# Joined changes around a two-layer transformer kernel: keys through memory, quantisation two steps ahead, a new order table, and products without a reader on TensorE

## The chip, the cores and the metric

The kernel runs as one launch on one core of a Trainium2 chip. The metric is device time in microseconds (us), the median of several executions. Engines are named as in the profile: PE is TensorE's matmul, PEld its weight load, DVE is VectorE, ACT is ScalarE, POOL is GpSimd, SP is SyncE, which issues most transfers.

## The reference, cut to what matters

x has 16 sequences of 128 tokens of 512 numbers; ctx has the same shape. Four sublayers follow each other, each on the layer norm of the stream:

```python
x = x + _L0_xattn_ref(_layernorm(x), ctx, ctx)   # out = V @ sigmoid(Q^T K / sqrt(128)), per sequence
x = x + _L0_ffn_ref(_layernorm(x), w_cls, bias, w_gate_up, w_down)
    # 32 experts of 256 slots, top 8 of 64 choices: silu(g) * u, down, weighted sum per token
x = x + _L1_xattn_ref(_layernorm(x), ctx, ctx)   # 16 heads of 32, causal softmax
x = x + _L1_ffn_ref(_layernorm(x), w_gate_up, w_proj)
    # both weights ternary-quantised in groups of 64; silu(gate) * up, rms norm, projection
```

## The kernel before

The program has three blocks that follow one another; at the end of each block all engines meet.

**Stage A** does the first sublayer, one sequence per step (about 10 us each), and works out which token goes to which slot of which expert. TensorE turns the sequence's context, ACT halves it into `vT` (`halve_values`, L302), and vT is one operand of the products. DVE forms the routing weights (L497). SP's queue holds, in each step: two loads, a store of zero rows, the store of the routing input `xr` (L209), of the stream (L210) and of the weights (L215). In the last steps `load_first` puts the first experts' weights into the same queue.

**Stage B** does the 32 experts, one per step i: POOL gathers tokens, PE turns them and multiplies by gate and up (L891), ACT forms the gate (L817), DVE the product h (`multiply`, L947), PE multiplies by down (L907), ACT and DVE weight the two halves of y (L856, L972), and POOL adds them to `sums` in memory, two scatters per expert (L795). Woven in are 48 tiles of the *second* layer's feed-forward weights, three in two steps: ACT narrows a tile (L823 to L825), DVE quantises it in eight operations (`quantise`, L952 to L961), PE turns it (`turn_tile`, L919) into one bank `turn_bank`, ACT copies that out (`keep`, L831), SP stores it. Tile i is narrowed and quantised in step i and turned in step i+1. On each engine these come in a fixed order: DVE does the tiles of step i, then h of expert i+1, then its half of y of expert i. At the block's end POOL waits until all scatters have landed (`added`).

**stage_cd** does the last two sublayers in an order of PLACES. Sequence b has its steps at places `start(b) + offset`, pair s of hidden chunks (64 in all, 8 for each block of 2 sequences) at `FIRST + 3 s`. For a sequence: DVE adds the two sums (`combine`, L1402) and takes statistics, POOL the root (`root`, L1145), DVE normalises, PE turns context and normalised rows (`turn_inputs`, L1268), ACT keeps both (kT at L1192, qT), PE makes scores (L1294), ACT scales them (`keep_scores`, L1204), POOL masks, DVE takes maxima, ACT exponents (L1210). Then PE turns the attention (L1304), DVE copies it, PE multiplies by the context (L1312). Norm and turn again (`turn_out`), and XT is ready for the pairs: gate and up (L1328), projection (L1357). POOL also widens the second layer's weights from bf16 (CAST, L1163), three casts of 1024 columns for each of the 8 weight chunks, which SP loads two chunks ahead. On each engine the instructions stand in the order of the places.

Of the kernel before, what the change touches and what calls it, by code (L numbers as in the profile page):

```python
# [13 lines left out]
P = 128  # L14
# [21 lines left out]
def shared(nc, top, x_d, ctx_d, wcls_d, wgu_d):  # L36
# [13 lines left out]
    g.slot_token = dram("slot_token", (g.E * CAP, 1), F32)  # L50
    g.sums = [dram(f"sums_{s}", (g.B * P, g.D), F32) for s in range(2)]
# [57 lines left out]
def stage_a(nc, g, wcls_d, bias_d):  # L109
# [4 lines left out]
    with ExitStack() as st:  # L114
# [60 lines left out]
        xr_stored = sems("xr_stored")  # L175
# [19 lines left out]
        with nc.Block() as block:  # L195
            @block.sync
            def _(sp):
# [24 lines left out]

                store(0, 0)
                sp.wait_ge(zero_made, 1)
                for p, i in steps(sp):
# [5 lines left out]
                    sp.dma_start(g.sums[1][bass.ts(UNROLL * p + i, P), :], zero_rows[:]).then_inc(sums_set, 16)  # L231
                    if there(p, i + 1):
# [9 lines left out]
                for s in range(2):  # L242
                    sp.wait_ge(xr_stored[s], 16 * B // 2)
                    sp.wait_ge(weights_stored[s], 16 * B // 2)
# [44 lines left out]
            def _(act):  # L289
# [369 lines left out]
def stage_b(nc, g, wgu_d, wdn_d, fgu_d, fpr_d):  # L659
# [18 lines left out]
    TILE_NO = (0, 2, 3, 5)  # L678

    with ExitStack() as st:  # L680
# [22 lines left out]
        turn_bank = g.psum[:, 7, 0:D // 2].bitcast(BF16).rearrange("p (b n) -> p b n", n=P)  # L703
# [23 lines left out]
        class Tile:  # L727

            def __init__(self, p, i, proj):  # L730
                self.p, self.i, self.proj = p, i, proj
                self.number = TILES * (p + i // UNROLL) + TILE_NO[i % UNROLL] + proj
                self.slot = 2 + i // 2 if proj else i % 2
# [3 lines left out]
        def tiles(p, i):  # L737
            return [Tile(p, i, proj) for proj in ((0, 1) if i % 2 == 0 else (0,))] if there(p, i) else []

        with nc.Block() as block:  # L740
            @block.sync
            def _(sp):
# [8 lines left out]

                for p, i in steps(sp):
                    for t in tiles(p, i):

                        ahead = 4 if t.proj else 2
                        if there(p, i + ahead):
                            sp.wait_ge(wb_ready, t.number + 1)
                            load_tile(g, sp, p, i + ahead, t.proj)
# [4 lines left out]
                    for t in tiles(p, i - 1):  # L763
# [4 lines left out]
                for t in tiles(NROUND - 1, UNROLL - 1):  # L768
                    store(t)
# [4 lines left out]
            def _(pool):  # L774
# [32 lines left out]
                for s in range(2):  # L807
                    pool.wait_ge(added[s], 16 * NH * E // 2)

            @block.scalar  # L810
            def _(act):
# [15 lines left out]
                def keep(t):  # L827
                    act.wait_ge(q_turned, t.number + 1)
# [746 lines left out]
```

## Time and profile before

| | us |
|---|---|
| median of 3 runs (lowest to highest) | 1044.38 (1042.52 to 1045.13) |
| the profiled execution's own time | 1041.66 |
| its span in the trace | 1039.9 |
| PE busy in the span | 916.4 (88%) |
| DVE, ACT, POOL busy | 724.3, 526.9, 291.4 |
| stage A, about | 9 to 198 |
| stage B, about | 198 to 499 |
| stage_cd: first transfer, first gate product, end | 499.92, 554.26, 1039.9 |

Times in the trace count from the start of the span. A busy time is a sum over the span; which engine holds the end back is read stage by stage. PEclk in the rows is the granted clock of TensorE, 1.00 for 2.4 GHz and 0.50 for 1.2 GHz.

### The profile page before, as it was taken

How to read it: one execution, taken by the hardware profiler on the slowest of the kernel's cores; microseconds unless marked ns; L12 is line 12 of the kernel's file. 1: busy time of each engine (PE TensorE's matmuls, PEld its weight loads, DVE VectorE, ACT ScalarE, POOL GpSimd, SP SyncE). 2: the span in 40 equal slices, each digit the busy share in tenths (PEclk: the TensorE clock that was granted, in tenths of full speed). 3: DMA queues.
4: the chain of work that ended last, by engine and by line, in shares of the span. 5: the costliest groups of instructions: out<-in, count | busy, mean ns of one | idle time of the engine just before them, and what ended most of it. 6: DMA issues, size and time to landing. Idle time of an engine off the chain costs nothing.

```text
span 1039.9 us, 19248 instructions
## 1 busy us (share of the span) xinstructions
PE 916.4 (88%) x6485; PEld 768.5 (74%) x6485; DVE 724.3 (70%) x1634; ACT 526.9 (51%) x1334; POOL 291.4 (28%) x305
## 2 busy tenths in 40 slices
PE   7898985288889988895388999999999999999997
PEld 3454543277677766773287999999999999999996
DVE  4688886358886878677346777767777776777654
ACT  3545553247665666564254555445565445555222
POOL 1111111236765666554236311110111110111000
PEclk9999997599999999998557999999999999999999
DMA  3443466159998989892415102010020200200000
GB/s 118 139 136 126 131 218 241 32 152 295 308 289 265 311 245 326 273 238 53 156 61 174 41 1 82 1 57 27 1 82 1 82 1 12 71 1 22 2 21 21
DMA packets 85272, 125.17 MB, mean 120 GB/s; under 512 B 19030, under 2 KB 31382, under 8 KB 85168
## 3 DMA queue, kind: packets, MB, share of 16 engines
q1 hardware_dynamic: 70512, 113.74, 32.7%
q0 software_dynamic: 14336, 10.05, 4.9%
q8 instruction: 62, 1.02, 0.4%
q14 instruction: 42, 0.34, 0.1%
q10 hardware_dynamic: 320, 0.02, 0.0%
HBM read 108.20 MB, written 40.14 MB: 143 GB/s over the span
## 4 chain that ended last, share of the span: by engine, by line
PE 49%; ACT 1%; DVE 1%; DMA 0%; issue 0%; DVEq 0%; SPq 0%; POOL 0%; ACTq 0%
PE psum L1328 24%; PE psum L1357 12%; PE psum L1312 6%; PE psum L1304 3%; PE psum L1268 2%; PE psum L1294 2%; PE psum L1393 1%; DMA rows<-sums 0%; ACT att L1204 0%; ACT d_work L1210 0%; ACT L1210 0%; ACT XT L1220 0%; SPq L1095 0%; DVE x_rows L1495 0%; DVE XT L1456 0%
## 5 line engine op out<-in xcount | busy, mean ns | idle before, releaser
L891 PE MATMUL psum<-xT,w_gu 128*128 128x128 f32 x1216 | 145.1, 279 | 4.9 <-issue 3.3
L891 PEld LDWEIGHTS psum<-xT,w_gu 128*128 128x128 f32 x1216 | 140.6, 194 | 8.9 <-issue 8.6
L1328 PE MATMUL psum<-XT,w_gate 128*128 128x256 f32 x1024 | 136.8, 287 | 1.5 <-DVE XT L1456 1.5
L1328 PE MATMUL psum<-XT,w_up 128*128 128x256 f32 x1024 | 136.5, 286 | 0.0
L1328 PEld LDWEIGHTS psum<-XT,w_gate 128*128 128x128 f32 x1024 | 130.6, 193 | 4.7 <-issue 1.9
L795 POOL DMA_INDIRECT sums<-y,token_of x64 | 104.6, 1634 | 88.2 <-ACT y L856 49.3
L1328 PEld LDWEIGHTS psum<-XT,w_up 128*128 128x128 f32 x1024 | 126.9, 191 | 0.0
L1226 ACT ACTIVATE d_gate<-psum 128x512 f32<-128x512 f32 x64 | 38.2, 598 | 146.7 <-PE psum L1328 146.7
L1357 PE MATMUL psum<-w_proj,d_h_lo 128*128 128x512 f32 x256 | 104.3, 408 | 0.4 <-DVE d_h_lo L1477 0.4
L1357 PE MATMUL psum<-w_proj,d_h_hi 128*128 128x512 f32 x256 | 100.4, 392 | 0.0
L1210 ACT ACTIVATE att<-att,att_neg_max 128x128 f32<-128x128 f32 x240 | 93.2, 395 | 0.0
L907 PE MATMUL psum<-w_dn,h 128*128 128x512 f32 x152 | 74.7, 621 | 13.3 <-issue 8.6
L784 POOL DMA_INDIRECT xg<-routed_input,token_of x64 | 70.4, 1100 | 55.4 <-issue 43.3
L1427 DVE COPY attT<-psum 128x512 f32<-128x512 f32 x64 | 44.2, 691 | 49.4 <-PE psum L1304 49.3
L1312 PEld LDWEIGHTS psum<-c_ctx,attT 128*128 128x128 f32 x512 | 70.0, 209 | 1.1
L1312 PE MATMUL psum<-c_ctx,attT 128*128 128x32 f32 x512 | 68.5, 281 | 0.0
L274 POOL TENSOR_TENSOR rstd<-veps,pow_half 128x1 f32<-128x1 f32 x32 | 17.8, 557 | 153.4 <-DVE veps L101 153.4
L368 PE MATMUL psum<-ctx,xn 128*128 128x512 f32 x128 | 58.7, 602 | 0.0
L377 PE MATMUL psum<-th,vT 128*128 128x512 f32 x128 | 57.6, 593 | 0.9 <-issue 0.9
L1150 POOL TENSOR_TENSOR o_rstd<-o_veps,pow_half 128x1 f32<-128x1 f32 x16 | 8.8, 549 | 173.7 <-DVE o_veps L101 173.7
L1192 ACT COPY kT<-psum 128x512 f32<-128x512 f32 x16 | 9.4, 586 | 92.5 <-PE psum L1268 88.4
L1357 PEld LDWEIGHTS psum<-w_proj,d_h_lo 128*128 128x128 f32 x256 | 48.2, 188 | 10.6 <-DVE d_h_lo L1477 0.8
(167 smaller groups left out, 1808.5 us busy)
## 6 DMA issues: line engine op xcount, KB each, us to landing
w_gu<-in_L_ffn_w_gate_up SPq DMA_DIRECT2D x32, 1024.0 KB, 9.5
w_dn<-in_L_ffn_w_down SPq DMA_DIRECT2D x32, 512.0 KB, 7.2
q_raw<-in_L_ffn_w_gate_up SPq DMA_DIRECT2D x32, 256.0 KB, 5.6
X<-in_x SPq DMA_DIRECT2D x16, 256.0 KB, 3.0
ctx<-in_ctx SPq DMA_DIRECT2D x16, 256.0 KB, 3.5
routed_input<-xr SPq DMA_DIRECT2D x16, 256.0 KB, 2.0
sums<-X SPq DMA_DIRECT2D x16, 256.0 KB, 2.4
sums<-zero_rows SPq DMA_DIRECT2D x16, 256.0 KB, 3.6
```

What stands on the lines that cost most here:

```text
L368: nc.tensor.matmul(score_bank[k % 3], xn[j % 2][:, n * P:(n + 1) * P], ctx[j % UNROLL][:], start=True, stop=True).then_inc(scores_done, 1)
L377: last = nc.tensor.matmul(out_bank, vT[j % 2][:, n, :], th[j % 2][:, n, :], start=(n == 0), stop=(n == NC - 1))
L784: pool.indirect_dma_start(out=xg[s][:, n, :], out_offset=None, in_=g.routed_input, in_offset=bass.IndirectOffsetOnAxis(ap=g.token_of[:, e ...
L795: pool.indirect_dma_start(out=g.sums[s], out_offset=bass.IndirectOffsetOnAxis(ap=g.token_of[:, e * NH + n:e * NH + n + 1], axis=0), in_=y[ ...
L891: last = nc.tensor.matmul(bank[:, f, n * P:(n + 1) * P], w_gu[j % 4][:, c, (f0 + f) * P:(f0 + f + 1) * P], xT[j % 2][:, c, n * P:(n + 1) * ...
L907: last = nc.tensor.matmul(y_bank[n], h[i % 2][:, k, n * P:(n + 1) * P], w_dn[i][:, k, :], start=(k == 0), stop=(k == NI - 1))
L1210: last = nc.scalar.activation(att[s][:, r, c, :], att[s][:, r, c, :], ACT.Exp, bias=neg_top[s][:, r, c:c + 1], accum_out=total[s][:, r, c: ...
L1226: nc.scalar.activation(gate[:], gate_bank, ACT.Tanh, scale=0.5).then_inc(tanh_done, 1)
L1312: last = nc.tensor.matmul(out_bank[s][:, r, c, :], attT[s][r % 2][:, c, :], ctx[b % CTXS][:, head * HD:(head + 1) * HD], start=True, stop= ...
L1328: last = nc.tensor.matmul(bank[:, j, :], w[:, PAIR * p + j, c, :], x[:, c, :], start=(c == 0 and k == 0), stop=(c == NC - 1 and k == 1))
L1357: last = nc.tensor.matmul(proj_bank[t], hp[:, j, t * P:(t + 1) * P], w_proj[:, PAIR * p + j, :], start=(p == 0 and j == 0 and k == 0), sto ...
L1427: nc.vector.tensor_copy(attT[s][r % 2][:], score_bank[s][1 + r % 2]).then_inc(attT_kept[s], 1)
```

## The change

1. Stage A's SP stores each vT into a new tensor `keys` in memory, 256 KB per sequence, ahead of the xr store of the sequence before it; ACT's `halve_values` waits for the store of two sequences before. stage_cd loads its keys from there into three buffers; PE no longer turns the context and ACT no longer copies kT. The scores' scale is doubled, since vT is halved.
2. Stage B narrows and quantises two steps ahead (LEAD = 2). Three tiles come before the first expert and none in the last two steps. turn_bank has two halves, so that the second tile of a step has its own. Step 0 turns three tiles. POOL no longer waits for the landed scatters at the end of the block; in stage_cd SP and ACT wait for them ahead of their loads of the sums.
3. In stage_cd the first loads are two keys and two contexts, then three rows of sums_0 on SP's queue and three of sums_1 on ACT's. The starts are 10, 14, 30, 42, ... for 10, 12, 24, 36, ..., and FIRST is 37 for 31. Combine, statistics, root and norm of sequence 2 come at FRONT = 21. The first two weight chunks are widened at places 5 to 10. ACT takes an exponent of a constant at the block's start.
4. `keep_warm` issues ident x ident products into a bank that nobody reads: 36 at the start, 2 ahead of scores(0), 8 after scores(1) once scores(0) are kept, 2 in each of seven steps, 16 after XT of sequence 0.

```diff
+                def store_keys(p, j):
+                    b = UNROLL * p + j
+                    sp.wait_ge(vt_kept, b + 1)
+                    sp.dma_start(g.keys[b].rearrange("q (c n) -> q c n", c=NC), vT[j % 2][:]).then_inc(keys_stored[j % 2], 16)
...
                     sp.dma_start(g.sums[1][bass.ts(UNROLL * p + i, P), :], zero_rows[:]).then_inc(sums_set, 16)
+                    if there(p, i + 2):
+                        store_keys(p, i + 2)
                     if there(p, i + 1):
                         store(p, i + 1)
...
                     wait_from(act, out_done, UNROLL * p + j - 1)
+                    wait_from(act, keys_stored[j % 2], 16 * (2 * p + j // 2))
                     nc.scalar.mul(vT[j % 2][:], vt_bank, 0.5).then_inc(vt_kept, 1)
...
-        turn_bank = g.psum[:, 7, 0:D // 2].bitcast(BF16).rearrange("p (b n) -> p b n", n=P)
+        turn_bank = [g.psum[:, 7, s * D // 2:(s + 1) * D // 2].bitcast(BF16).rearrange("p (b n) -> p b n", n=P) for s in range(2)]
...
+        def tiles_turned(p, i):
+            return [t for j in range(0 if (p, i) == (0, 0) else LEAD - 1, LEAD) for t in tiles(p, i + j)]
...
-                for s in range(2):
-                    pool.wait_ge(added[s], 16 * NH * E // 2)
...
-                    wait_from(pe, q_kept, t.number)
+                    wait_from(pe, q_kept, t.number - t.proj)
...
-                    for t in tiles(p, i - 1):
+                    for t in tiles_turned(p, i):
                         turn_tile(t)
...
+                for j in range(LEAD):
+                    for t in tiles(0, j):
+                        quantise(t)
                 multiply(0, 0)
                 for p, i in steps(dve):
-                    for t in tiles(p, i):
+                    for t in tiles(p, i + LEAD):
                         quantise(t)
...
-EARLY = 10
-FIRST = 31
-ROWS, CTXS, XROWS = 4, 4, 8
+EARLY = (10, 14, 30)
+FRONT = 21
+FIRST = 37
+ROWS, CTXS, KEYS, XROWS = 4, 4, 3, 8
...
                 for b in range(2):
-                    load_rows(b)
+                    load_keys(b)
                     load_ctx(b)
+                for s in range(2):
+                    sp.wait_ge(g.added[s], 16 * g.NH * E // 2)
+                for b in range(3):
+                    load_sum(sp, b, 0)
                 for q in range(2):
                     load_weights(q)
-                load_rows(2)
+                load_keys(2)
                 load_ctx(2)
...
-                    pe.wait_ge(ctx_in[b % CTXS], 16 * (b // CTXS + 1))
                     if n:
                         pe.wait_ge(attT_kept[s], RG * n)
-                    turn(keys_bank[s], ctx[b % CTXS], keys_turned[s])
                     pe.wait_ge(xn_ready[s], n + 1)
                     turn(queries_bank[s], xn, queries_turned[s])
...
+                def keep_warm(n, bank):
+                    for _ in range(n):
+                        nc.tensor.matmul(g.psum[:, bank, 0:P], g.ident[:], g.ident[:], start=True, stop=True)
+
                 pe.wait_ge(set_up, 1)
+                keep_warm(36, 7)
                 for place in PLACES:
+                    if place == EARLY[0] + 2:
+                        keep_warm(2, 7)
+                    if place == EARLY[0] + 7:
+                        pe.wait_ge(scores_kept[0], RG)
+                        keep_warm(8, 3)
+                    if EARLY[0] + 7 < place < EARLY[1] + 11:
+                        keep_warm(2, 3)
+                    if place == EARLY[1] + 15:
+                        pe.wait_ge(XT_done[0], 1)
+                        keep_warm(16, 3)
```

On DVE, the last operations of stage B: before, the fourth tile from the end (q_out_3) is followed by h of expert 31, y of expert 30, a whole tile, and y of expert 31.

```order
L961 TENSOR_TENSOR q_out_3<-q_wb_3,q_over 128x512
L947 TENSOR_TENSOR h_1<-gate_1,psum 128x512
L972 TENSOR_SCALAR y_0<-psum,b_weight 128x512
L952 TENSOR_REDUCE q_total<-q_size_1 128x8
L953 TENSOR_SCALAR q_scale<-q_total 128x8
L954 TENSOR_SCALAR q_least<-q_scale 128x8
L955 TENSOR_TENSOR q_over<-q_size_1,q_least 128x512
L956 TENSOR_TENSOR q_step<-q_over,q_scale 128x512
L957 TENSOR_TENSOR q_step<-q_step,q_sign_1 128x512
L958 TENSOR_TENSOR q_over<-q_step,q_wb_1 128x512
L961 TENSOR_TENSOR q_out_1<-q_wb_1,q_over 128x512
L972 TENSOR_SCALAR y_1<-psum,b_weight 128x512
```

Now the last tile's end stands ahead of h of expert 30, and h and y of expert 31 have nothing between them:

```order
L982 TENSOR_TENSOR q_out_1<-q_wb_1,q_over 128x512
L968 TENSOR_TENSOR h_0<-gate_0,psum 128x512
L996 TENSOR_SCALAR y_1<-psum,b_weight 128x512
L968 TENSOR_TENSOR h_1<-gate_1,psum 128x512
L996 TENSOR_SCALAR y_0<-psum,b_weight 128x512
L996 TENSOR_SCALAR y_1<-psum,b_weight 128x512
```

The three tiles of the last two steps, the one shown whole among them, have moved two steps up.

On POOL, the first instructions of stage_cd before: the roots of sequences 0 and 1 (c_rstd), the masks, then the casts of the first weights.

```order
L1145 TENSOR_TENSOR c_rstd_0<-c_veps_0,pow_half 128x1
L1145 TENSOR_TENSOR c_rstd_1<-c_veps_1,pow_half 128x1
L1155 AFFINE_SELECT d_work<-d_work 128x512 x4
L1155 AFFINE_SELECT att<-att 128x512 x4
L1163 CAST w_gate<-gu_bf_0 128x1024
L1163 CAST w_up<-gu_bf_0 128x1024
L1163 CAST w_proj<-pr_bf_0 128x1024
```

And now:

```order
L1213 CAST w_gate<-gu_bf_0 128x1024
L1213 CAST w_up<-gu_bf_0 128x1024
L1213 CAST w_proj<-pr_bf_0 128x1024
L1195 TENSOR_TENSOR c_rstd_0<-c_veps_0,pow_half 128x1
L1213 CAST w_gate<-gu_bf_1 128x1024
L1213 CAST w_up<-gu_bf_1 128x1024
L1213 CAST w_proj<-pr_bf_1 128x1024
L1195 TENSOR_TENSOR c_rstd_1<-c_veps_1,pow_half 128x1
L1205 AFFINE_SELECT d_work<-d_work 128x512 x4
```

Three casts, which wait for the first weight chunk's load, stand ahead of the root of sequence 0, and three of the second chunk ahead of that of sequence 1.

On PE, the first instructions of stage_cd before; L1268 turns context and normalised rows, L1294 is scores, L1304 and L1312 are the attention's turns and products.

```order
L1268 MATMUL psum<-ident,c_ctx_0 128x128 x4
L1268 MATMUL psum<-ident,c_xn 128x128 x4
L1268 MATMUL psum<-ident,c_ctx_1 128x128 x4
L1268 MATMUL psum<-ident,c_xn 128x128 x4
L1294 MATMUL psum<-kT,qT 128x128 x32
L1304 MATMUL psum<-ident,d_work 128x128 x8
L1312 MATMUL psum<-c_ctx_0,attT_0_0 128x32 x4
L1304 MATMUL psum<-ident,att 128x128 x4
```

And now, with the products without a reader at L1413, the turn of normalised rows at L1317, scores at L1342 and the attention's turns at L1352:

```order
L1413 MATMUL psum<-ident 128x128 x36
L1317 MATMUL psum<-ident,c_xn 128x128 x4
L1413 MATMUL psum<-ident 128x128 x2
L1342 MATMUL psum<-kT_0,qT 128x128 x16
L1317 MATMUL psum<-ident,c_xn 128x128 x4
L1342 MATMUL psum<-kT_1,qT 128x128 x16
L1413 MATMUL psum<-ident 128x128 x8
L1352 MATMUL psum<-ident,d_work 128x128 x4
L1413 MATMUL psum<-ident 128x128 x2
L1352 MATMUL psum<-ident,d_work 128x128 x4
```

The turns of the context are gone, and products of ident stand ahead of and between the sequence's own.

## Rows read from the trace of the kernel before

**Rows 1.** Windows by stage, whole program; columns in the first line shown.

```profile
core 0: us, PE busy (x) PEld busy (x) DVE busy (x) ACT busy (x) POOL busy (x), PEclk, DMA share, GB/s
...
230.00:470.00 240.00, 211.29 (x1492) 168.21 (x1492) 188.43 (x387) 150.21 (x280) 149.56 (x109) 1.00 0.93 283
...
500.00:554.30 54.30, 34.57 (x225) 31.38 (x225) 26.52 (x51) 25.20 (x90) 21.31 (x29) 0.50 0.36 121
...
576.00:1036.80 460.80, 458.23 (x3686) 432.37 (x3684) 321.52 (x543) 227.18 (x691) 61.99 (x88) 1.00 0.08 26
```

**Rows 2.** Page, the chain that ended last, by line (share of span).

```profile
PE psum L1328 24%; PE psum L1357 12%; PE psum L1312 6%; PE psum L1304 3%; PE psum L1268 2%; PE psum L1294 2%; PE psum L1393 1%; DMA rows<-sums 0%; ACT att L1204 0%; ACT d_work L1210 0%; ACT L1210 0%; ACT XT L1220 0%; SPq L1095 0%; DVE x_rows L1495 0%; DVE XT L1456 0%
```

**Rows 3.** Waits, second sublayer's body, 230 to 470: total, times, longest.

```profile
DVE y L972 <- PE psum L907: 15.3, 6, 3.1
...
PE psum L919 <- ACT q_wT L831: 10.7, 14, 0.8
```

**Rows 4.** Timeline, end of the second sublayer: start, duration, engine, line.

```profile
476.69 0.58 ACT L817 ACTIVATE gate<-psum 128x512 f32<-128x512 f32 x1
...
479.98 1.60 POOL L795 DMA_INDIRECT sums<-y,token_of  x1 [1.92 <-ACT y L856]
...
484.26 0.68 DVE L947 TENSOR_TENSOR h<-gate,psum 128x512 f32<-128x512 f32 x1
...
486.01 3.78 PE L907 MATMUL psum<-w_dn,h 128*128 128x512 f32 x4 [1.00 <-DVE y L972]
...
493.11 1.55 POOL L795 DMA_INDIRECT sums<-y,token_of  x1 [0.30 <-issue]
499.92 0.32 SPq L1095 DMA_DIRECT2D x_rows<-sums  x1
```

**Rows 5.** Timeline, the third sublayer's first sequences.

```profile
503.21 0.69 DVE L1402 TENSOR_TENSOR x_rows<-x_rows,rows 128x512 f32<-128x512 f32 x1 [3.15 <-DMA rows<-sums]
...
505.27 0.57 POOL L1145 TENSOR_TENSOR c_rstd<-c_veps,pow_half 128x1 f32<-128x1 f32 x1 [10.61 <-DVE c_veps L101]
...
511.45 2.09 PE L1294 MATMUL psum<-kT,qT 32*128 32x128 f32 x32
...
520.01 1.03 POOL L1163 CAST w_gate<-gu_bf 128x1024 fp32r<-128x1024 bf16 x1
...
524.48 1.76 PE L1312 MATMUL psum<-c_ctx,attT 128*128 128x32 f32 x8
...
545.79 1.11 PE L1268 MATMUL psum<-ident,c_xn_out 128*128 128x128 f32 x4 [1.31 <-DVE c_xn_out L106]
...
554.26 3.76 PE L1328 MATMUL psum<-XT,w_gate 128*128 128x256 f32 x16 [1.49 <-DVE XT L1456]
```

**Rows 6.** Timeline of TensorE alone, the same stretch, half clock.

```profile
526.05 1.09 PE L1304 MATMUL psum<-ident,att 128*128 128x128 f32 x4
526.94 1.06 PE L1304 MATMUL psum<-ident,d_work 128*128 128x128 f32 x4
```

**Rows 7.** Windows inside that stretch (columns as in Rows 1).

```profile
497.50:512.00 14.50, 4.66 (x24) 3.56 (x28) 4.51 (x11) 1.17 (x2) 1.11 (x2) 0.50 0.76 259
...
527.00:540.00 13.00, 13.00 (x65) 13.00 (x63) 6.27 (x12) 5.75 (x30) 2.53 (x3) 0.50 0.20 63
```

**Rows 8.** Timeline of TensorE alone in the main loop, full clock.

```profile
654.88 0.97 PE L1312 MATMUL psum<-c_ctx,attT 128*128 128x32 f32 x8
655.68 0.63 PE L1304 MATMUL psum<-ident,att 128*128 128x128 f32 x4
...
660.78 0.60 PE L1268 MATMUL psum<-ident,c_ctx 128*128 128x128 f32 x4
661.22 0.60 PE L1268 MATMUL psum<-ident,c_xn 128*128 128x128 f32 x4
```

**Rows 9.** Timeline, the first sublayer's end; then the page's DMA landings.

```profile
169.50 0.25 DVE L497 SCALAR_TENSOR_TENSOR weight<-w,factor,fits 128x32 f32<-128x32 f32 x1 [3.08 <-DMA routed_input<-weight]
...
routed_input<-xr SPq DMA_DIRECT2D x16, 256.0 KB, 2.0
```

More of the change, by code:

```diff
@@ L678, in stage_b @@
     TILE_NO = (0, 2, 3, 5)
+    LEAD = 2
     with ExitStack() as st:
@@ L732, in __init__ @@
                 self.number = TILES * (p + i // UNROLL) + TILE_NO[i % UNROLL] + proj
+                self.last = self.number + (i % 2 == 0 and not proj)
                 self.slot = 2 + i // 2 if proj else i % 2
@@ L840, in keep_x @@
                     nc.scalar.copy(weight[:, e, :], xg[j % 2][:, :, D + e]).then_inc(weights_kept, 1)
+                for j in range(LEAD):
+                    for t in tiles(0, j):
+                        narrow(t)
                 keep_x(0, 0)
@@ L845, in _ @@
                 for p, i in steps(act):
-                    for t in tiles(p, i):
+                    for t in tiles(p, i + LEAD):
                         narrow(t)
@@ L851, in _ @@
                         silu(p, i + 1)
-                    for t in tiles(p, i - 1):
+                    for t in tiles_turned(p, i):
                         keep(t)
@@ L961, in quantise @@
                     nc.vector.tensor_tensor(out[t.slot][:], w_[:], over[:], ALU.add).then_inc(out_ready, 1)
+                for j in range(LEAD):
+                    for t in tiles(0, j):
+                        quantise(t)
                 multiply(0, 0)
                 for p, i in steps(dve):
-                    for t in tiles(p, i):
+                    for t in tiles(p, i + LEAD):
                         quantise(t)
@@ L1009, in stage_cd @@
         w_gate, w_up = sb("w_gate", [P, HT, NC, P], F32R), sb("w_up", [P, HT, NC, P], F32R)
+        X = sb("x_rows", [P, XROWS, D])
+        rows = [sb(f"rows_{s}", [P, D]) for s in range(ROWS)]
+        attT = [two(f"attT_{s}", [P, NC, P]) for s in range(2)]
         w_proj = sb("w_proj", [P, HT, D], F32R)
         gu_bf, pr_bf = two("gu_bf", [P, 2, PAIR, NC, P], BF16), two("pr_bf", [P, PAIR, D], BF16)
-        X = sb("x_rows", [P, XROWS, D])
         XT = two("XT", [P, 2, NC, BT], F32R)
@@ L1082, in widened_at, with front, fronts_at, load_sum @@
         def widened_at(place):
-            n = place - (FIRST - 13)
+            n = place - (EARLY[0] - 5) if place < FIRST - 13 else place - (FIRST - 13)
+            if (n < 2 * STEP) != (place < FIRST - 13):
+                return None
             return (n // STEP, n % STEP) if 0 <= n < STEP * NP else None
+        def front(b):
+            return FRONT if b == 2 else start(b)
+        def fronts_at(place, offset):
+            return [b for b in range(B) if front(b) + offset == place]
+        def load_sum(eng, b, k):
+            dst = X[:, b % XROWS, :] if k == 0 else rows[b % ROWS][:]
+            eng.dma_start(dst, g.sums[k][bass.ts(b, P), :]).then_inc(rows_in[b % ROWS], 16)
         with nc.Block() as block:
@@ L1094, in load_rows @@
                         sp.wait_ge(out_stored[n % 4], 16 * (n // 4 + 1))
-                    sp.dma_start(X[:, b % XROWS, :], g.sums[0][bass.ts(b, P), :]).then_inc(rows_in[b % ROWS], 16)
-                    sp.dma_start(rows[b % ROWS][:], g.sums[1][bass.ts(b, P), :]).then_inc(rows_in[b % ROWS], 16)
+                    for k in range(2):
+                        load_sum(sp, b, k)
                 def load_ctx(b):
@@ L1237, in squares_of @@
                     nc.scalar.activation(square, h[s % 2], ACT.Square).then_inc(squared, 1)
+                nc.scalar.activation(exp_there[:], g.pow_half[:], ACT.Exp)
+                for s in range(2):
+                    act.wait_ge(g.added[s], 16 * g.NH * E // 2)
+                for b in range(3):
+                    load_sum(act, b, 1)
                 for place in PLACES:
@@ L1282, in scores @@
                     pe.wait_ge(qT_kept[s], n + 1)
-                    pe.wait_ge(kT_kept[s], n + 1)
+                    pe.wait_ge(kT_in[b % KEYS], 16 * (b // KEYS + 1))
                     if n:
                         pe.wait_ge(out_read[s], n)
-                    if n >= 2:
-                        pe.wait_ge(XT_done[s], n - 1)
+                    turned_out = sum(lane(m)[0] == s and start(m) + 16 < start(b) + 2 for m in range(b))
+                    if turned_out:
+                        pe.wait_ge(XT_done[s], turned_out)
                     means = sum(FIRST + MEAN_AT + STEP * NP * m < start(b) + 2 for m in range(NB))
```

76 lines of the change are left out of this document (40 added, 36 removed).

## Prediction

> **What bounds the kernel now.** I read the windows by stage first [rows 1]. In the main loop PE is busy 458.2 of 460.8 us at the full clock, so there each PE instruction taken away shortens the end. In the body of the experts, 230 to 470, PE has 211.3 of 240 and DVE 188.4: neither is full, the two wait for each other. From 500 to 554.3, the lead-in before the first gate product, PE is busy 34.6 of 54.3 and its clock is 0.50, that is 1.2 GHz. The chain that ended last [rows 2] says the same of the main loop: it is PE's lines, L1268 (the turns, those of the keys among them) with 2%, and almost nothing else. So four stretches are priced apart: stage A, stage B, the lead-in and the main loop. Prices are from the profiled execution of 1041.66 us; it lies 2.72 below the median of 1044.38, and I add that difference back at the end.
>
> **Main loop.** A key turn is four PE instructions. At the full clock it starts at 660.78 and the next turn at 661.22 [rows 8]: 0.44 us. Four of the sixteen lie in the lead-in or at its edge; the other 12 give 12 x 0.44 = **-5.3**. ACT's kT copies go too, but ACT has 227 busy of 461 [rows 1] and nobody on the path waits for it; nothing. The order of the pairs to one another stays, so nothing else is counted here. The keys' loads replace no load, and the DMA share is 0.08; nothing.
>
> **Stage A.** SP gets 16 more stores of 256 KB. A like store lands after a median of 2.0 us [rows 9], steps are some 10 us, so vT's buffer is free long before ACT wants it two steps later. Only at the end is a transfer awaited: DVE's routing weight waits 3.08 us for the weights of two steps before to land [rows 9], behind the experts' first loads in the same queue. The keys' store of one sequence more stands ahead. In the experts' stage 283 GB/s flow [rows 1], at which 262 kB take 0.93 us: **+0.9**, from 0 (the store ends ahead of the jam) to +2.5 (it jams as well).
>
> **Stage B.** Step 0 now turns three tiles ahead of its down product, where it turned none. A turn of four is 0.44 at the full clock [rows 8], and where the bank is not free PE waits 0.77 for ACT's copy (10.7 / 14) [rows 3]: 3 x 0.44 plus one to two such waits, **+2.3**; from 0, if h(0) is late anyway, to +3.0. In the body the second half of turn_bank removes those 14 waits, 10.7 us at most. What of it reaches the end depends on DVE: only 6 times did DVE wait for the down product (15.3 us) [rows 3], and in the steps where it did not, DVE's own chain sets the time. I take a bit under half, **-5.0**; from 0 to -10.7.
>
> At the end h of expert 31 (484.26) stood behind a whole tile though its gate was ready at 477.27 (476.69 + 0.58) [rows 4], and the down product of expert 31 began at 486.01, after it. With the tiles gone, h can start at 477.3, down(31) follows down(30) at once and has ended before 481 at the full clock (half of 3.78 is 1.89). Then POOL's scatters bind: the first of expert 30 starts at 479.98 as before, and the last two of before stand 1.86 apart (1.55 and 0.30 idle) [rows 4]. Four of them end at 479.98 + 3 x 1.86 + 1.55 = 487.1; before the last ended at 493.11 + 1.55 = 494.66. That is **-7.5**. Bounds: -5 (POOL waits for y once more) and -8. From the last scatter's end to SP's first load there were 5.26 us (499.92 - 494.66). In it lay the wait for the landed scatters; how much is not shown. SP now issues two keys and two contexts first and only then waits, so the wait is covered; the meeting of the engines remains. I take **-0.9**, between 0 and -2.
>
> **Lead-in.** Times t count from SP's first load (499.92 before). Before: root(0) at t = 5.3, scores(0) 11.5, first product 24.6, turn_out(0) 45.9, gates(0) 54.3 [rows 5]. POOL now has three casts ahead of root(0), and these wait for the first weight chunk. Ahead of that chunk's end lie 4 key and context loads, 6 loads of sums and the chunk's 3: 13 of 256 KB. From 497.5 to 512.0 the core moved 259 GB/s x 14.5 us = 3.76 MB [rows 7], 14.3 such transfers in the 12.1 us after the first issue: 0.85 each. The second had landed when DVE added the rows at 503.21, t = 3.3 [rows 5], which leaves 1.6 for the start. No row shows loads on two queues at once; if they share the 259 GB/s, 13 take 13 x 0.85 + 1.6 = 12.6, if ACT's three came on top of it 10 take 10.1. I take 12.6, the moved bytes being those of all queues. The Trainium skill ("DMA: Bandwidth & Descriptors", "Issuing engines are not separate DMA queues") says that a second issuing engine saves only the time of issue, since all run on the same 16 engines; it agrees with 12.6, and no row here shows it. Three casts of 1.03 [rows 5] end at t = 15.7, root(0) (0.57) at 16.3: eleven later than before.
>
> From the root's end to scores(0) it was 5.6 (505.84 to 511.45) [rows 5], with the second sequence's rows and the key turn between; without those I take 2.6, an estimate. So scores(0) stand at about 18.9 to 21.0. root(1), behind three more casts, is done at 20.0; 2.6 and 2.09 of scores later, and with an us that ACT spends on scores(0) in between, scores(1) end near 25.8. The 36 products have long ended by then and PE has been idle, so, as the row of 497.5 to 512 shows with its 4.66 busy us [rows 7], I expect 0.50 at the scores. The 8 products, 16 passes of 0.22 (0.89 / 4 [rows 6]), run to 29.3 and I expect the clock to rise in or just behind them: PE has work without a gap from here. The eight attention steps then take, at the full clock, a turn 0.44, products 0.80 (654.88 to 655.68) [rows 8], and two ident products, each of two passes like the key turn's, 0.44: 1.68, taken as 1.8 with the semaphores: 14.4 in all. Before, at half clock, a turn took 0.89 (526.05 to 526.94) and products 1.57 (524.48 to 526.05) [rows 5, 6]. turn_out(0) comes at 44.4 against 45.9. From it to gates(0) were 8.5; now DVE's norm of sequence 1 stands only six places behind, its turn waits for it, and scores(2) come before the gates: I take 10, gates(0) at **54.5** against 54.3. The late root eats what the clock gives. But these gates run at the full clock (1.9, half of 3.76 [rows 5]), and one key turn less lies behind: **-0.5** to the point where both loops are steady. If POOL's casts came earlier or later, this moves one for one.
>
> Sum: +0.9 + 2.3 - 5.0 - 7.5 - 0.9 - 5.3 - 0.5 = -16.0. 1041.66 - 16.0 = 1025.7, and with 2.72 back **1028**.
>
> **The rivals.** (a) The clock stays at 0.50 through the lead-in. For it: from 527 to 540 PE was busy 13.00 of 13.00 us with turns and narrow products, and the clock was 0.50 throughout [rows 7]; the added products are a quarter of each step only. Against it: ident x ident at 128 columns is like the experts' and the gates' products, which run at 1.00. The step is then 0.89 + 1.57 + 0.89 = 3.35, eight of them 26.8 instead of 14.4: +12.5, and about 0.5 for gates at half, 1028 + 13 = 1041: 0.3% below, at the edge of no change. The Trainium skill ("TensorE: Matmul & The Clock Gate", "Part 4: PE-mode transpose") says that transposes do not count as busy for the clock; the row of 0.50 agrees with it. By that rule alone these steps would stay slow, and the time is this rival's. (b) The first chunk lands with the rows, or the casts cost less: root(0) at t = 10 to 12, then ACT's exponents bind next and gates(0) comes about 5 earlier: 1023. (c) The expert stage gives nothing: DVE sets the body (0 for -5.0), and the tail's gain of 7.5 goes to half into a wait of SP for landed scatters and tiles: 1028 + 5 + 4 = 1037. (d) Slower: `halve_values` waits for its store in each step. If a keys' store, which SP issues behind others, lands more than two steps (20 us) after vT, each of 14 steps pays the excess; a median landing of 2.0 [rows 9] paid whole is 14 x 2.0 = 28, 1056. It ends above before once the excess is over 1.4 us a step. The landing of 2.0 against 20 us speaks against it. That the change doesn't do what it says could hold for the ident products alone: they then are (a).
>
> **How the numbers follow.** A measurement of this kernel can tell about 0.3%, 3.1 us. The forecast (1024 to 1033) gets 0.50, (a) 0.21, (b) 0.14, (c) 0.11, (d) 0.04. Faster by over 0.3%: forecast, (b), (c) and half of (a), 0.86; within 0.3%: the other half of (a), 0.10; slower 0.04. The range reaches from (b) with the body's far bound, 1019, to the edge of (a), 1040.
>
> **What would show it.** Right: no key turns in the main loop, and it 5 us shorter; the last scatter's end 7 to 8 us nearer to h of expert 31 than before; SP's wait for scatters hidden; POOL's root(0) directly behind three casts at t near 16; PEclk 0.50 at scores(0), 1.00 from about t = 30. Wrong: PEclk 0.50 up to the gates (then (a)); root(0) before t = 12 (then (b)); the experts' body as long as before, with DVE never waiting (then (c)); ACT waiting for a DMA at vT (then (d)). The least sure terms are the body's -5.0 and the landing of the first chunk.

## The result and the profile after

The changed kernel takes 1017.5 us (median of 4 runs, 1016.53 to 1019.46) against 1043.45 of the kernel before in the same comparison: ratio 0.9755, 95% interval 0.9729 to 0.9781. It is faster, as forecast, but by 2.5% and not by 1.6%: 1017.5 lies 1.5 below the range.

The profiled execution has a span of 1015.0, 24.9 less than before. It splits like this; each number is the difference of the same distance in the two traces. y is here ACT's half of it (L856, now L881); DVE's half of expert 30 stood behind h of expert 31 before and would move the border between body and end:

| stretch | forecast | measured |
|---|---|---|
| start to h of expert 0 (h at 212.24, now 214.31) | +0.9 | +2.1, of which 1.6 lie ahead of the trace's first record of the clock (at 9.4, now 11.0) |
| h of expert 0 to y of expert 1 | +2.3 | +1.4 |
| y of expert 1 to y of expert 30 (244.2, now 229.1) | -5.0 | **-15.1** |
| y of expert 30 to the end of the last scatter (16.1, now 8.6) | -7.5 | -7.6 |
| last scatter to the first load of stage_cd (5.26, now 3.58) | -0.9 | -1.7 |
| first load to the first projection (75.3, now 75.9) | -0.5 | +0.7 |
| first to last projection (459.05, now 454.36) | -5.3 | -4.7 |

So one term is off by ten, the experts' body, and the rest together by 1.2. The body goes from ACT's y of expert 1 (234.38 before, 237.80 after) to that of expert 30, in the kernel before and in the changed one:

```profile
478.55 0.69 ACT L856 ACTIVATE y<-psum,b_weight 128x512 f32<-128x512 f32 x1 [0.81 <-PE psum L907]
```

```profile
466.88 0.69 ACT L881 ACTIVATE y<-psum,b_weight 128x512 f32<-128x512 f32 x1 [1.22 <-PE psum L930]
```

The windows of the kernel after, columns as in [rows 1], which they answer:

```profile
core 0: us, PE busy (x) PEld busy (x) DVE busy (x) ACT busy (x) POOL busy (x), PEclk, DMA share, GB/s
230.00:470.00 240.00, 222.25 (x1582) 177.58 (x1580) 198.69 (x406) 156.55 (x293) 161.80 (x115) 1.00 0.93 286
479.20:489.00 9.80, 9.66 (x72) 9.47 (x72) 1.06 (x2) 1.32 (x2) 0.00 (x0) 0.85 0.91 333
498.00:506.00 8.00, 6.38 (x74) 5.50 (x74) 4.25 (x9) 5.12 (x16) 3.76 (x7) 0.50 0.30 100
506.00:523.00 17.00, 15.38 (x140) 15.06 (x138) 12.16 (x24) 12.15 (x60) 3.12 (x6) 1.00 0.01 1
523.00:529.90 6.90, 5.52 (x27) 5.38 (x27) 4.25 (x7) 0.18 (x1) 2.90 (x4) 0.51 0.00 0
534.60:1009.00 474.40, 472.28 (x3822) 446.13 (x3819) 336.42 (x567) 234.08 (x723) 77.06 (x105) 1.00 0.12 43
```

In the body PE is now busy 222 of 240 where it was 211, DVE 199 where it was 188: more of the same work in the same stretch. In the lead-in the clock is 0.50 at the scores, as forecast, 1.00 through the attention steps, and 0.51 once more ahead of the gates, which was not forecast.

The waits of the body, after, in the form of [rows 3]: total, times, longest.

```profile
DVE y L996 <- PE psum L930: 4.7, 5, 1.0
...
PE psum L930 <- issue: 0.6, 3, 0.2
```

The row of the bank, PE behind ACT's q_wT, is gone, and DVE's wait for the down product fell from 15.3 to 4.7. Three more rows of the same view of the kernel before, which the prediction did not use, tell what else PE waited for ahead of the down product (L907 is now L930); the first of them has fallen to 0.6:

```profile
PE psum L907 <- issue: 8.6, 11, 0.9
...
PE psum L907 <- DVE y L972: 1.9, 2, 1.1
...
PE psum L907 <- DVE h L947: 0.9, 1, 0.9
```

One step, that of the down product of expert 13, shows the wait for the bank and the one put down to issue. PE of the kernel before, start, duration, operation, and in brackets the idle time ahead of it:

```profile
330.27 0.39 PE L919 MATMUL psum<-ident_b,q_out 128*128 128x128 bf16 x4
331.42 0.38 PE L919 MATMUL psum<-ident_b,q_out 128*128 128x128 bf16 x4 [0.77 <-ACT q_wT L831]
332.70 1.98 PE L907 MATMUL psum<-w_dn,h 128*128 128x512 f32 x4 [0.90 <-issue]
```

The second turn waits 0.77 for ACT's copy, and then the down product waits 0.90 more for nothing that the trace names. The same step after:

```profile
330.47 0.61 PE L942 MATMUL psum<-ident_b,q_out 128*128 128x128 bf16 x8
330.92 1.94 PE L930 MATMUL psum<-w_dn,h 128*128 128x512 f32 x4
```

Eight turns in a row, and the down product directly behind them: from the first turn to the down product 0.45 us where it was 2.43.

The end of stage B and the start of stage_cd, after:

```profile
473.89 1.55 POOL L818 DMA_INDIRECT sums<-y,token_of  x1 [0.31 <-issue]
479.02 0.32 SPq L1147 DMA_DIRECT2D kT<-keys  x1
...
491.26 1.04 POOL L1213 CAST w_gate<-gu_bf 128x1024 fp32r<-128x1024 bf16 x1 [15.82 <-DMA pr_bf<-proj_q]
...
494.23 0.57 POOL L1195 TENSOR_TENSOR c_rstd<-c_veps,pow_half 128x1 f32<-128x1 f32 x1
...
498.03 2.09 PE L1342 MATMUL psum<-kT,qT 32*128 32x128 f32 x32
```

The last scatter starts at 473.89. Counted from the first load (479.02), the first cast runs at t = 12.2, root(0) at 15.2 and scores(0) at 19.0; forecast were 12.6, 15.7 and 18.9.

And PE in the attention steps, after:

```profile
511.86 0.63 PE L1352 MATMUL psum<-ident,d_work 128*128 128x128 f32 x4
512.33 0.61 PE L1413 MATMUL psum<-ident 128*128 128x128 f32 x4
512.78 0.98 PE L1361 MATMUL psum<-c_ctx,attT 128*128 128x32 f32 x8
513.59 0.64 PE L1352 MATMUL psum<-ident,att 128*128 128x128 f32 x4
...
521.90 0.66 PE L1317 MATMUL psum<-ident,c_xn_out 128*128 128x128 f32 x4 [1.49 <-DVE c_xn_out L107]
...
524.93 6.18 PE L1413 MATMUL psum<-ident 128*128 128x128 f32 x32 [1.38 <-DVE XT L1520]
530.95 0.60 PE L1317 MATMUL psum<-ident,c_xn 128*128 128x128 f32 x4
```

A step (turn, two products without a reader, attention products) takes 1.73 (511.86 to 513.59); 1.8 was taken. Behind the steps PE is idle for 1.49 and 1.38 us, and the 16 products (32 passes in the rows, two for each product) that follow take 6.0: the clock is at 0.50 in most of them (523.0 to 529.9).

### The profile page after: what moved, and what is told of

Same layout as the page of the kernel before. It is cut to its first block, busy times and chain, and to the rows that moved or that the text cites. A ratio compares the mean times of both kernels' runs of the same rounds, so it can differ in the third digit from the quotient of the medians.

```text
span 1015.0 us, 19504 instructions
## 1 busy us (share of the span) xinstructions
PE 912.1 (90%) x6573; PEld 768.4 (76%) x6573; DVE 726.0 (72%) x1634; ACT 518.2 (51%) x1319; POOL 293.9 (29%) x305
## 4 chain that ended last, share of the span: by engine, by line
PE 49%; ACT 1%; DVE 1%; DMA 1%; SPq 0%; POOL 0%; issue 0%; DVEq 0%; ACTq 0%
PE psum L1377 24%; PE psum L1406 12%; PE psum L1361 5%; PE psum L1352 3%; PE psum L1342 2%; PE psum L1317 1%; PE psum L1413 1%; DMA pr_bf<-proj_q 1%; PE psum L1457 1%; ACT att L1249 0%; ACT d_work L1255 0%; SPq L1123 0%; ACT att L1255 0%; ACT d_work L1249 0%; DVE c_xn L107 0%
## 5 line engine op out<-in xcount | busy, mean ns | idle before, releaser
L914 PEld LDWEIGHTS psum<-xT,w_gu 128*128 128x128 f32 x1216 | 140.2, 194 | 12.7 <-issue 12.3
L930 PE MATMUL psum<-w_dn,h 128*128 128x512 f32 x152 | 72.7, 607 | 6.3 <-DVE y L996 4.9
L1361 PEld LDWEIGHTS psum<-c_ctx,attT 128*128 128x128 f32 x512 | 63.7, 192 | 1.2
L1361 PE MATMUL psum<-c_ctx,attT 128*128 128x32 f32 x512 | 62.7, 266 | 0.0
L1242 ACT COPY qT<-psum 128x512 f32<-128x512 f32 x16 | 9.4, 587 | 90.4 <-PE psum L1317 90.4
## 6 DMA issues: line engine op xcount, KB each, us to landing
w_gu<-in_L_ffn_w_gate_up SPq DMA_DIRECT2D x32, 1024.0 KB, 10.0
```

Source lines behind the costliest of these rows:

```text
L914: last = nc.tensor.matmul(bank[:, f, n * P:(n + 1) * P], w_gu[j % 4][:, c, (f0 + f) * P:(f0 + f + 1) * P], xT[j % 2][:, c, n * P:(n + 1) * ...
L930: last = nc.tensor.matmul(y_bank[n], h[i % 2][:, k, n * P:(n + 1) * P], w_dn[i][:, k, :], start=(k == 0), stop=(k == NI - 1))
L1361: last = nc.tensor.matmul(out_bank[s][:, r, c, :], attT[s][r % 2][:, c, :], ctx[b % CTXS][:, head * HD:(head + 1) * HD], start=True, stop= ...
```

## The experiments

Times are medians; a ratio is to the kernel before on the same chip, in the same comparison (1041.5 to 1042.2). The changed kernel itself has 0.9755.

**One turn bank again, in the changed kernel.** What of the body's 15 us comes from the bank, and what from quantising two steps ahead.

```diff
-        turn_bank = [g.psum[:, 7, s * D // 2:(s + 1) * D // 2] ... for s in range(2)]
+        turn_bank = [g.psum[:, 7, 0:D // 2] ...] * 2
-                    wait_from(pe, q_kept, t.number - t.proj)
+                    wait_from(pe, q_kept, t.number)
-                act.wait_ge(q_turned, t.last + 1)
+                act.wait_ge(q_turned, t.number + 1)
```

> The changed kernel with one turn bank again: the second tile of a step waits for ACT's copy of the first. Theory 2 (only the copy's 0.77 counts, the rest of the body's gain came from quantising two steps ahead): 6 to 9 longer, 1023 to 1027. Theory 3 (the two steps ahead gave it all): within 2 of the changed kernel's 1017.5.

1032.7, ratio 0.9906 (0.9879 to 0.9932). The body takes 241.9, 12.8 more. Its waits from 230 to 470:

```profile
DVE y L996 <- PE psum L930: 14.6, 6, 3.1
...
PE psum L942 <- ACT q_wT L852: 10.7, 14, 0.8
...
PE psum L930 <- issue: 7.9, 11, 0.8
```

All three rows of the kernel before are back, with two steps ahead still in place. The time is theory 1's; its 13 to 16 for the body is missed by 0.2.

**One turn bank, but the register loaded early.** PE branches in the down product on a register, which says if an expert uses more than 128 of its slots. In the program its load (`both`) stands behind the turns.

```diff
+                    more = both(pe, p, i)
                     for t in tiles_turned(p, i):
                         turn_tile(t)
-                    down(p, i, both(pe, p, i))
+                    down(p, i, more)
```

> As the run with one turn bank, but the register that the down product branches on is loaded ahead of the turns and not behind them. Theory 1: the 0.90 us behind the wait goes, some 7 us of the 15 come back, 1023 to 1027; the idle row of the down product put down to issue falls from about 8 us to under 3. If the idle is the branch or the fetch of instructions and not the register's load, the time stays at that of the run with one bank.

1025.2, ratio 0.984 (0.9801 to 0.9879); the body 236.4, 5.5 less than with the late load. Its waits:

```profile
PE psum L942 <- ACT q_wT L852: 11.5, 15, 0.8
...
DVE y L997 <- PE psum L930: 10.5, 6, 2.3
...
PE psum L930 <- issue: 0.2, 1, 0.2
```

The bank's row stays (11.5), the row of issue is 0.2. Only the register's load has moved; the branch on it is still behind the turns. So the second idle time was that load, which in the run before came only after the bank's wait: 7.9 us in 11 times there, 0.2 here, and 5.5 of the 12.8 us of the body.

**The turn bank in two halves alone, in the kernel before.**

```diff
-        turn_bank = g.psum[:, 7, 0:D // 2] ...
+        turn_bank = [g.psum[:, 7, s * D // 2:(s + 1) * D // 2] ... for s in range(2)]
-                    wait_from(pe, q_kept, t.number)
+                    wait_from(pe, q_kept, t.number - t.proj)
```

> The kernel before with the turn bank in two halves and nothing else of the change. Theory 1: the body's whole 15 us come with this alone, 1026 to 1031. Theory 2: 6 to 9, 1034 to 1037. Theory 3: no change, 1043.

1026.5, ratio 0.9846 (0.9807 to 0.9884), the body 228.5, 15.7 less; the whole change took off 15.1. Its waits from 230 to 470:

```profile
DVE y L973 <- PE psum L908: 2.8, 4, 0.9
...
PE psum L908 <- issue: 0.4, 2, 0.2
```

PE has no row any more in which it waits for ACT's copy of the bank, the row of issue is 0.4 for 8.6, and DVE's wait for the down product 2.8 for 15.3. The two halves alone give all of the body's gain, and some six tenths of the change's.

**No product without a reader**, in the changed kernel: all five calls of `keep_warm` and their two waits taken out.

```diff
-                keep_warm(36, 7)
...
-                    if place == EARLY[0] + 7:
-                        pe.wait_ge(scores_kept[0], RG)
-                        keep_warm(8, 3)
-                    if EARLY[0] + 7 < place < EARLY[1] + 11:
-                        keep_warm(2, 3)
...
```

> The changed kernel without any product without a reader. If they hold the clock up: the granted clock is 0.50 from the scores of sequence 0 to the first gate products, an attention step takes 0.89 + 1.57 = 2.5 us for 1.73, eight of them 6 more, gates at half 1.8 more, but the 8 and the 16 products themselves (2.4 and 6.2, of which some 3 stood on the path) are saved: 2 to 4 us slower, 1019 to 1022. If the turns and narrow products raise the clock by themselves: 4 to 7 faster, 1010 to 1014.

1020.8, ratio 0.9795 (0.9763 to 0.9826), span 3.4 longer than that of the changed kernel. The granted clock is 0.50 from 476.6 to 541.5, an attention step takes 2.46, the gates 3.67. The clock and the prices of the first theory came, and so did its time: 3.3 us more in the medians. The trace puts only 1.8 of the 3.4 between the first load and the first gates (57.4 for 55.6); the rest lies ahead of stage_cd, where the edit changes nothing. Five profiled runs with the order of the changed kernel there and all products in place (the changed kernel and those with one bank, the register loaded early, one step ahead and the keys last) have 54.8 to 58.5 for that stretch, as the clock rises sooner or later. So the time speaks for the products: the two kernels' runs don't meet (1020.3 to 1021.4 and 1016.5 to 1019.5), though the intervals of their ratios just do. How much the products are worth, 2 or 3 us, isn't shown.

**The roots ahead of the casts**, first with the casts between roots and masks (below), then, at place EARLY[1] + 5, with the casts behind the masks.

```diff
-                    if w is not None:
+                    if w is not None and place >= FIRST - 13:
                         widen(*w)
+                    if place == EARLY[1] - 2:
+                        for q in range(2):
+                            for k in range(3):
+                                widen(q, k)
```

> The changed kernel, but on GpSimd the six first casts stand behind the roots of sequences 0 and 1, ahead of the masks. In the changed kernel the root of sequence 0 ran at 494.23 though its variance was ready at 489.82. Theory A (the casts ahead of the roots hold the lead-in): scores(0) and scores(1) come some 5 us sooner, but the masks of sequence 0 now wait for six casts (some 4 us): 1 to 3 us faster than the changed kernel, 1014.5 to 1016.5. Theory B (attention and not the root sets the lead-in): within 1 of 1017.5.

> As the run with the roots first, but the six casts stand behind the masks of both sequences as well. Theory A: the whole 4 to 6 us come, 1011.5 to 1013.5, with scores(1) some 5 us sooner after the first load and the clock at the scores still 0.50 or 1.00 as the 36 products end. Theory B: within 1 of 1017.5.

The first run missed: 1024.8, ratio 0.9837 (0.9816 to 0.9857), slower by 7 where 1 to 3 faster was expected. The masks waited for six casts, as thought, and PE stood idle behind the scores for 3.29 us. What was not thought of is what the clock then did. Windows (columns as in [rows 1]) and PE of this run:

```profile
487.00:500.00 13.00, 9.79 (x127) 8.86 (x125) 5.13 (x10) 3.13 (x6) 4.97 (x6) 0.98 0.67 247
...
505.30:530.00 24.70, 24.17 (x116) 23.88 (x117) 13.12 (x26) 12.63 (x60) 3.53 (x6) 0.50 0.03 12
```

```profile
505.30 1.11 PE L1356 MATMUL psum<-ident,d_work 128*128 128x128 f32 x4 [3.29 <-ACT d_work L1259]
...
514.43 1.10 PE L1356 MATMUL psum<-ident,d_work 128*128 128x128 f32 x4
...
517.74 1.09 PE L1356 MATMUL psum<-ident,att 128*128 128x128 f32 x4
```

The scores ran at full clock, with PE idle it fell, and then 24.7 us of nearly unbroken work (24.17 busy) stayed at 0.50, with steps of 3.31 (514.43 to 517.74). That is the prediction's rival (a), which priced the step at 3.35, and it came with the same two products in each step that run at 1.00 in the changed kernel.

The second run did what was expected: 1012.2, ratio 0.9715 (0.9699 to 0.9731). Sequence 1's scores start 18.1 after the first load for 23.8. The execution that was profiled is the longest of its five (1017.6; the others 1010.6 to 1012.2), so its trace shows less of the gain than the median.

**One step ahead and not two**, in the changed kernel.

```diff
-    LEAD = 2
+    LEAD = 1
```

> The changed kernel with tiles narrowed and quantised one step ahead and not two. If the tail's gain is the place of the last tiles on VectorE: h of expert 31 stands behind one whole tile again (4.2 to 4.4 us), the first step turns two tiles for three (about 1 less), and the body stays: 3 to 4 slower than the changed kernel, 1020 to 1022. If the tail's gain is something else (the wait of GpSimd, the scatters): within 1 of 1017.5.

1020.2, ratio 0.9801 (0.9784 to 0.9819). From y of expert 30 to the last scatter's end 12.4 for 8.6. DVE at the end:

```profile
465.88 0.42 DVE L982 TENSOR_TENSOR q_out<-q_wb,q_over 128x512 bf16<-128x512 bf16 x1
466.37 0.69 DVE L968 TENSOR_TENSOR h<-gate,psum 128x512 f32<-128x512 f32 x1
```

h of expert 31 stands directly behind a whole tile again. With the tiles two steps ahead the end takes 8.6, with one 12.4, with none 16.1, in the kernel before and in the one with the halves alone. The mechanism of the end is shown.

**Without the first 36 products.**

```diff
-                keep_warm(36, 7)
```

> The changed kernel without the first 36 products alone. Their clock has fallen by the scores of sequence 0 (0.50 from 492.3, scores from 498.0): no change, 1016.5 to 1018.5. If they still help the later rise: the clock rises later than 506.0 minus the first load's 479.0, that is t = 27, and the time is 1 to 3 slower.

1017.1, ratio 0.9773 (0.9753 to 0.9793): no change to tell. The first gates come 54.7 after the first load, so the 36 give nothing here. They even cost a little: the first cast runs 11.1 after the first load here and 11.0 in the run without any product, 12.2 in the changed kernel and up to 12.6 in the other runs that have the 36 and this order. Why transfers land later beside them no run shows.

**The last 16 products**: left out, or put where PE was idle (the diff; the other run has its first three lines alone), both on the version with the casts behind the masks.

```diff
-                    if place == EARLY[1] + 15:
-                        pe.wait_ge(XT_done[0], 1)
-                        keep_warm(16, 3)
+                    if place == EARLY[0] + 16:
+                        keep_warm(6, 1)
+                    if place == EARLY[0] + 17:
+                        keep_warm(24, 1)
```

> The kernel with the six casts behind the masks, and the last 16 products replaced by 6 ahead of the turn of sequence 0's output and 24 behind the last attention products, in a bank that needs no wait. Theory (the products keep the clock up as long as TensorE has no idle stretch, and the 16 behind their wait came after the clock had fallen and then stood 2.5 to 3 us in the path): the clock stays 1.00 from its rise in the scores to the gates, sequence 1's output is turned 3 to 4 us sooner, 1008 to 1010. If the clock falls all the same: 24 products take 10.5 us at half clock, and it is 4 to 6 slower, 1016 to 1018.

> The kernel with the six casts behind the masks, without the last 16 products. They stood 2.5 to 3 us in the path of sequence 1's output and saved 1.7 at the first gate products (3.7 at half clock for 2.0): without them 0 to 2 faster, 1010 to 1012.5, with the first gate products at 0.50. If they were worth more than they cost: 1 to 3 slower, 1013 to 1015.

Filled: 1010.0, ratio 0.9698 (0.9678 to 0.9719), the upper end of what was expected of a clock that stays up. Left out: 1011.9, ratio 0.9713 (0.9696 to 0.9731), with the first gates at 0.50 (3.78 us); against 1012.2 with the 16 that is no difference to tell. In the filled version the clock is 1.00 from 485.2 to 1004.0, 2 us from the end of the span:

```profile
496.00:525.50 29.50, 26.28 (x276) 25.44 (x276) 20.06 (x37) 16.82 (x73) 15.82 (x20) 1.00 0.19 60
```

The first gates come 46.1 after the first load, 48.2 with the 16 left out, 52.9 with them (in that longest execution), 55.6 in the changed kernel. This version is faster than both kernels. Its gain of 2 us over the two others is at the edge of what the runs can tell: the intervals overlap.

**The keys' store behind the others in stage A.** 

```diff
-                    if there(p, i + 2):
-                        store_keys(p, i + 2)
                     if there(p, i + 1):
                         store(p, i + 1)
                     if there(p, i - 2):
                         store_weights(p, i - 2)
+                    if there(p, i + 2):
+                        store_keys(p, i + 2)
```

> The changed kernel with stage A's store of the keys behind the stores of the routing input and of the weights in each step of SP's queue. If the keys' store ahead of the awaited transfer is what made stage A longer (VectorE waited 3.84 us for the weights, 3.08 before, and h of expert 0 came 2.1 later): that wait falls to 2.5 to 3.1 and h of expert 0 comes 1 to 2 sooner, 1015.5 to 1017 in time. If the extra bytes alone make the queue late: no change, 1017.5.

1022.3, ratio 0.9797 (0.9763 to 0.9831), with runs from 1018.0 to 1024.0. DVE's awaited weights, first in this run, then in the changed kernel:

```profile
172.36 0.25 DVE L509 SCALAR_TENSOR_TENSOR weight<-w,factor,fits 128x32 f32<-128x32 f32 x1 [3.68 <-DMA routed_input<-weight]
```

```profile
171.28 0.25 DVE L509 SCALAR_TENSOR_TENSOR weight<-w,factor,fits 128x32 f32<-128x32 f32 x1 [3.84 <-DMA routed_input<-weight]
```

The wait did not fall, so the place of the store is not what made it longer. Nor is the store itself: in the run with the bank's halves alone, which is the kernel before and has no store of keys, the same wait is as long, and h of expert 0 comes at 214.9 (212.2 in the kernel before, 214.3 in the changed one).

```profile
172.14 0.25 DVE L497 SCALAR_TENSOR_TENSOR weight<-w,factor,fits 128x32 f32<-128x32 f32 x1 [3.97 <-DMA routed_input<-weight]
```

That the time is slower isn't settled: of the span's 7.3 us 2.9 lie between first load and first gates, where the clock rose at t = 30.1 for 27.0 (t from the first load), 3.0 in a stage B that the edit does not touch, and 1.3 ahead of h of expert 0.

**The key turns back on PE**, into a bank that nobody reads.

```diff
+                    pe.wait_ge(ctx_in[b % CTXS], 16 * (b // CTXS + 1))
+                    for c in range(NC):
+                        nc.tensor.transpose(chunks(4 * s + 1)[:, c, :], ctx[b % CTXS][:, c * P:(c + 1) * P], g.ident[:])
                     turn(queries_bank[s], xn, queries_turned[s])
```

> The changed kernel with the four turns of each sequence's context on TensorE again, into a bank that nobody reads; the keys still come from memory, and ACT has no copy to make. If a key turn is worth its 0.44 us at the full clock in the main loop and little in the lead-in: 12 to 13 of them, 5.3 to 5.7 slower, 1022 to 1024. If the main loop hides them: under 1 slower.

1025.3, ratio 0.9851 (0.982 to 0.9881), more than expected; the runs go from 1022.5 to 1028.7. In the trace of the shortest of them the span is 5.8 longer, and first to last projection takes 459.50 for 454.36: 5.1, where 12 x 0.44 = 5.3 was forecast.

## Why the prediction was wrong

It had the direction and the size of most terms; the step that failed is the body of stage B, "I take a bit under half, **-5.0**; from 0 to -10.7". The body gave 15.1, and the bank's two halves alone 15.7. Two things in the step were wrong.

- **The share.** The 10.7 us of [rows 3] were halved since DVE's own chain should set the time in the steps in which DVE did not wait for the down product. PE's rows say otherwise: of its 28.7 idle us in the 240, DVE ended only 2.8, in three waits, and each of these came just behind a wait for the bank. DVE's own waits for the down product, 15.3 us in six times, all fall in steps in which PE had waited for the bank (y of experts 1, 11, 13, 17, 25 and 27); with the halves alone 2.8 are left. So DVE waited for PE and not PE for DVE, and a wait of PE was on the path.
- **The bound.** 10.7 was taken as the most that the bank can give. The wait had a second cost in a row of its own, 8.6 us in 11 times ahead of the down product, put down to issue: the load of a register, which came only after the wait for the bank, as the run with the early load shows. 10.7 + 8.6 = 19.3 bound the gain, 15.1 came; part of the rest returned as waits of PE for other things (for gathered tokens 5.8 us for 3.4, for DVE's y 4.9 for 1.9, issue ahead of the gates 6.0 for 3.1).

The other steps, in their order.

- **Main loop**: right, 4.7 in the change and 5.1 with the key turns back, for 5.3.
- **Stage A**: +2.1 for +0.9, but nothing shows that the store costs anything: without it the wait was 3.08 in one trace and 3.97 in another, with it 3.6 to 4.4.
- **Start of stage B**: 1.4 for 2.3 is within the bounds by luck. It is, in these traces, a sum of two: the halves alone shorten this stretch by 1.9 (22.1 to 20.3), and from there the two steps ahead add 3.2, just over the bound of 3.0.
- **Tail**: right in mechanism and size, -7.6 for -7.5, h behind a tile, then POOL's scatters 1.86 apart. Between h and y of expert 31 now stands y of expert 30, but no tile. The sign that was named for it is wrong by the prediction's own sum: h of expert 31 moves with the end, and the distance from it to the last scatter's end went only from 10.4 to 10.2.
- **The gap** gave 1.7 for 0.9, within its bounds.
- **Lead-in**: the casts, root(0) and scores(0) came within 0.5 us of the forecast, in part by luck, since without the 36 products the same transfers land 1.2 sooner; the clock's levels came too, up to the attention's end, and turn_out(0) at t = 42.9 for 44.4. What failed is the 10 from there to gates(0): it took 12.7. Forecast missed the second fall of the clock, in PE's idle 1.49 and 1.38 us around the turn of sequence 0's output. It is the low clock that costs, and not the 16 products alone: without any product the stretch takes 12.6 as well, with the 16 left out and the casts behind the masks 12.6, and with the idle time filled 10.4. By that gates(0) came at 55.6 and not 54.5. And the sum was not the one of its terms: +0.2 to gates(0), -1.9 for gates at full clock and -0.4 for a key turn make -2.1 and not -0.5; measured are +1.3 to gates(0) and -0.6 behind it, +0.7.

**Rival (a)** did not happen in the changed kernel, but did in the run with the casts between roots and masks, at its price for a step. The rule behind it, of the Trainium skill ("TensorE: Matmul & The Clock Gate", "Part 4: PE-mode transpose"), fits that run and the one without products, where turns and narrow products stayed at 0.50 for the whole stretch; the changed kernel's 17 us at 1.00 hold the same turns, so the rule alone does not tell which of the two comes. **Rival (b)** is what the casts behind the masks gave: root(0) at t = 11.3, and 1012, 5 us less than the changed kernel. **(c)** and **(d)** did not happen; no wait of ACT for a store shows.

## What to carry to other kernels

A wait on an engine can cost more than its own row: here 10.7 us of waits for a bank had 8.6 us of a register's load behind them. Look for idle time put down to issue behind the wait, add both, and load registers ahead of the wait. Before halving a gain because another engine may bind, look whether that engine itself waits in the same steps. Products without a reader are worth trying in idle time just ahead of a stretch that runs at 0.50, and in idle time within one that runs at 1.00, with the time measured; here 36 that ended long before their stretch and 16 behind a wait, after the clock's fall, gave nothing that could be told.

## What the runs showed that was not expected

The same mixture of work ran at either clock. With a turn, two products without a reader and eight narrow products in each step, PE ran at 1.00 for 17 us in the changed kernel and at 0.50 for 24.7 us in the run with the casts between roots and masks. What differed is what PE did just before: 8 products without a gap ahead of the steps in the one, 3.29 idle us in the other, in which the clock fell. In three more runs (one bank, the casts behind the masks, the keys last) the first turn still began at 0.50 and the clock rose within 1 us, directly behind the 8 products; in the filled version scores at full clock were followed by the steps with less than 0.6 us idle at a time, and the clock stayed. So in these runs the mixture kept the clock that it got and did not raise it later; more than that they do not show. The fall cost some 11 us in the steps behind it, (3.31 - 1.73) x 7.
